# A pre-norm block with linear attention and a top-k router: first group in two halves, wide comparisons, ranks in halves, x + beta by accumulating transfers, and new orders

## The diff under test

- The first group of x is loaded, normalised, transposed and projected to keys in two halves. The second group's load goes from the head of ScalarE's queue to behind the weights and biases; Wk moves from SyncE's queue to ScalarE's.
- x + beta is no longer added by GpSimd in eight calls. x is loaded a second time, into xb_sb, in four transfers of 512 KB, and four transfers issued by GpSimd add beta to it with an accumulating write.
- Comparisons of the earlier tiles of a batch (J = 0, 1, 2) are one instruction over all later columns where they were two. They then need both halves of the score rows.
- A batch's rank is made in two halves in two banks; the two constant products of each column are done once for four columns. Products on the comparison results go ahead of the partial sums; for batches 2 and 3 four matmuls of zeros stand ahead of the products. Each half has its own mask (drop_first, drop_last).
- The last merge is split in two, and the last 128 KB are stored from ScalarE's queue.
- The four engines' lists and BANK_USES are reordered. Merges 0 to 3 go ahead of the last comparisons on VectorE. A helper scale_y on ScalarE is added but not called, as X1_BY is unchanged.

```diff
+    WIDE = (0, 1, 2, 3)
...
 # SyncE
-                if u != 1:
+                if u == 0:
+                    for h in range(2):
+                        t = TH // 2 * h
+                        sp.dma_start(x_sb[:, t:t + TH // 2, :], x_v[b, :, t:t + TH // 2, :]).then_inc(x0_in[h], 16)
+                elif u != 1:
...
+            for b in range(B):
+                sp.dma_start(xb_sb[:, T * b:T * b + T, :], x_v[b]).then_inc(xb_in[b], 16)
...
 # GpSimd
-            def add_beta(u):
-                a = TH * u
-                pool.wait_ge(x_in[u], 16)
-                if u == 0:
+            def add_beta(b):
+                if b == 0:
                     pool.wait_ge(beta_in, 16)
-                nc.gpsimd.tensor_tensor(xb_sb[:, a:a + TH], x_sb[:, a:a + TH],
-                                        beta_sb[:].unsqueeze(1).to_broadcast([P, TH, D]), ALU.add).then_inc(xb_done, 1)
+                pool.wait_ge(xb_in[b], 16)
+                nc.gpsimd.dma_start(xb_sb[:, T * b:T * b + T], beta_sb[:].unsqueeze(1).to_broadcast([P, T, D]),
+                                    accum_op=ALU.add).then_inc(xb_set[b], 16)
...
             roots1(3)
+            add_beta(0)
+            roots1(4)
+            add_beta(1)
             masks()
-            roots1(4)
-            add_beta(0)
-            add_beta(1)
             add_beta(2)
-            shifts1(3)
+            shifts1(4)
             add_beta(3)
-            shifts1(4)
...
 # ScalarE
-            act.dma_start(x_sb[:, TH:T, :], x_v[0, :, TH:T, :]).then_inc(x_in[1], 16)
             act.dma_start(w_sb[:, 0:P], wq).then_inc(w_in, 16)
+            act.dma_start(w_sb[:, P:2 * P], wk).then_inc(w_in, 16)
             act.wait_ge(bias_zero, 1)
             for n, vec in enumerate((bq, bk, bv)):
                 act.dma_start(bias_rows[0:1, n * P:(n + 1) * P], vec.unsqueeze(0)).then_inc(bias_in, 16)
+            act.dma_start(x_sb[:, TH:T, :], x_v[0, :, TH:T, :]).then_inc(x_in[1], 16)
             act.dma_start(bo_col[:], bo.unsqueeze(1)).then_inc(bo_in, 16)
...
+            act.wait_ge(merged_end, 1)
+            act.dma_start(out_v[B - 1, :, T - TH // 2:T, :], x_sb[:, B * T - TH // 2:B * T, :]).then_inc(out_stored, 16)
...
 # VectorE
-                c0, c1 = (P * (J + 1), HW) if part == 0 else (max(P * (J + 1), HW), T * P)
+                c0 = P * (J + 1) if part == 0 or b in WIDE else max(P * (J + 1), HW)
+                c1 = HW if part == 0 else T * P
...
             constants()
-            bn_x(0)
+            first_stats(0)
+            first_stats(1)
+            first_normalise(0)
             bn_x(1)
-            normalise1(0)
+            first_normalise(1)
+            bn_x(2)
             spread_bo()
-            bn_x(2)
-            bn_x(3)
             normalise1(1)
+            bn_x(3)
...
+            compare_own(3, 0)
             compare(3, 0, 1)
             compare(3, 1, 1)
-            compare_own(3, 0)
+            merge(2)
             compare(3, 2, 1)
             compare(3, 3, 1)
             compare(3, 4, 1)
             compare(3, 5, 1)
+            compare_own(3, 1)
             compare(3, 6, 1)
-            compare_own(3, 1)
-            merge(0)
-            drop(2)
-            merge(1)
-            merge(2)
             merge(3)
+            drop_first(2)
+            drop_first(3)
+            drop_last(2)
             merge(4)
             merge(5)
-            drop(3)
+            drop_last(3)
             merge(6)
             merge(7)
+            merge_end()
...
 # TensorE
+            def zeros(b):
+                o = take(("ra", b))
+                for _ in range(ZEROS):
+                    nc.tensor.matmul(o, idle16[:, 0:P], idle16[:], start=True, stop=True)
...
+            first_columns(2)
             row_sums(2, 0)
             row_sums(2, 1)
-            rank(2)
+            last_columns(2)
+            zeros(3)
+            first_columns(3)
             row_sums(3, 0)
+            first_rows(2)
+            last_rows(2)
             row_sums(3, 1)
-            rank(3)
+            first_rows(3)
+            last_columns(3)
+            last_rows(3)
```

More of the change, by code:

```diff
@@ L118, in preln_linear_attention_mod_ffn @@
         bank = ctx.enter_context(nc.psum_tensor("bank", [P, 8, HW], F32))
+        xb_in, xb_set = [sem(f"xb_in{b}") for b in range(B)], [sem(f"xb_set{b}") for b in range(B)]
+        x0_in = [sem(f"x0_in{h}") for h in range(2)]
         x_in = [sem(f"x_in{b}") for b in range(U)]
@@ L202, in preln_linear_attention_mod_ffn @@
         x1_by_dve = [u for u in range(U) if X1_BY[u] == "G"]
-        x1_by_pool = [u for u in range(U) if X1_BY[u] == "S"]
+        x1_by_pool = [u for u in range(U) if X1_BY[u] in "ST"]
+        scaled_by_act = [u for u in range(U) if X1_BY[u] == "T"]
         n3_by_act = [u for u in range(U) if NORM3[u] == "A"]
@@ L483, in y_stats, with scale_y @@
                 last.then_inc(y_squares_done, 1)
+            def scale_y(u):
+                act.wait_ge(r2_done, u + 1)
+                act.wait_ge(y_full, u + 1)
+                for t in range(TH):
+                    n = TH * u + t
+                    last = nc.scalar.activation(norm_sb[:, n], bank_of(("y", u))[:, t * P:(t + 1) * P], ACT.Copy,
+                                                scale=r2[:, n:n + 1])
+                last.then_inc(y_scaled, 1)
             def copy_xT(u):
@@ L525, in _ @@
+            square_k(0)
+            exp_q_half(1)
             copy_hT(2)
-            square_k(0)
+            copy_hT(3)
+            copy_hT(4)
             square_k(1)
-            copy_hT(3)
             exp_k_half(2)
-            copy_hT(4)
+            exp_k_half(3)
             ln_norms(0)
+            copy_wz()
             seed_norms(0)
+            exp_k_half(4)
             square_seed(0)
-            exp_k_half(3)
+            copy_hT(5)
+            copy_hT(6)
             square_k(2)
-            exp_q_half(1)
@@ L550, in _ @@
+            ln_norms(2)
+            square_k(6)
             exp_q_half(4)
-            normalise1(7)
-            copy_hT(6)
             copy_M(1)
+            exp_q_half(5)
             copy_hT(7)
[L555 to L560, removed]
             seed_norms(2)
             square_seed(2)
+            y_stats(2)
+            exp_k_half(7)
+            square_k(7)
+            norm_sum(0)
@@ L563, in _ @@
+            ln_norms(3)
             exp_q_half(6)
[L564 to L567, removed]
+            seed_norms(3)
+            copy_M(2)
+            square_seed(3)
             copy_xT(0)
-            seed_norms(3)
-            square_seed(3)
+            exp_q_half(7)
             copy_xT(1)
-            exp_q_half(7)
-            copy_M(2)
+            gelu(0, 0)
+            gelu(0, 1)
             copy_s_row(0)
-            gelu(0, 0)
@@ L651, in centre_wo, with first_stats, first_normalise @@
                 nc.vector.tensor_scalar(wo_c[:], wo_sb[:], wo_mean[:, 0:1], None, ALU.subtract).then_inc(wo_set, 1)
+            def first_stats(h):
+                dve.wait_ge(x0_in[h], 16)
+                nc.vector.bn_stats(bn1[:, h, :], pairs(x_sb, h)).then_inc(first_stats_done, 1)
+            def first_normalise(h):
+                dve.wait_ge(first_r_done, h + 1)
+                mean, _ = stats(bn1, 0, TH)
+                for n in range(2 * h, 2 * h + 2):
+                    last = nc.vector.tensor_scalar(norm_sb[:, n], x_sb[:, n], mean[:, n:n + 1], r1[:, n:n + 1],
+                                                   ALU.subtract, ALU.mult)
+                last.then_inc(first_h, 1)
             def bn_x(u):
@@ L822, in _ @@
             bn_x(6)
+            k_half(0)
+            bn_x(7)
+            k_half(1)
             normalise1(2)
+            normalise1(4)
             q_half(0)
[L825 to L827 removed]
             normalise1(5)
@@ L831, in _ @@
             k_half(2)
-            bn_x(7)
+            k_half(3)
+            normalise1(6)
             key_norms(0)
+            k_half(4)
             scale_v(0)
             scale_v(1)
-            k_half(3)
+            centre_wo()
+            key_sums(2)
             q_half(1)
-            centre_wo()
-            k_half(4)
+            key_sums(3)
             mask_vk(0)
-            key_sums(2)
-            key_sums(3)
+            k_half(5)
+            k_half(6)
             q_half(2)
+            key_norms(1)
@@ L875, in _ @@
+            y_stats(3)
+            y_gamma(3)
+            key_sums(7)
+            mask_vk(2)
+            x1_stats(2)
+            residual(3)
+            key_norms(3)
+            q_half(6)
+            q_half(7)
+            y_stats(4)
+            x1_stats(3)
+            y_gamma(4)
+            y_stats(5)
             score_cols(0, 0)
             score_cols(0, 1)
-            x1_stats(2)
-            x1_stats(3)
+            residual(4)
+            y_gamma(5)
             score_cols(1, 0)
@@ L926, in _ @@
             compare(1, 3, 1)
+            y_stats(6)
+            score_cols(4, 1)
+            y_gamma(6)
```

(123 more changed lines are left out.)

367 lines of the change are left out of this document (180 added, 187 removed), and 12 rows, old and new, of the table BANK_USES.

## What the kernel has to compute

```python
# x: (4, 1024, 128); H = 16 heads of DEPTH = 8; every W is 128 x 128
h = layernorm(x)
q = elu(h @ Wq + bq) + 1
k = elu(h @ Wk + bk) + 1
k = k / sqrt(sum(k * k, head) + 1e-6)
v = h @ Wv + bv
out = (q k^T) v per head                     # no softmax
y = h + out @ Wo + bo
x1 = x + layernorm(y) * gamma + beta
g = layernorm(x1)
scores = g @ w_router                        # (4, 1024)
top_idx = top_k(scores, 768)
ffn = g;  ffn[top_idx] = gelu(g[top_idx] @ w_block)
return x1 + ffn
```

## Baseline

| | |
|---|---|
| time, median of 3 runs | 100.13 us (99.97 to 101.6) |
| time of the profiled execution | 101.05 us |
| span of the profiled execution | 99.3 us |
| TensorE (PE) busy | 86.2 us (87%) |
| VectorE (DVE) busy | 88.2 us (89%) |
| ScalarE (ACT) busy | 67.1 us (68%) |
| GpSimd (POOL) busy | 64.9 us (65%) |
| chain of waits: DVE / issue / POOL / DMA | 63% / 12% / 9% / 5% |
| moved by DMA | 4.82 MB |

### Its profile

One profiled execution on the slowest core, in us unless ns is written; L12 is line 12 of the kernel. 1 busy time (PEld: TensorE's weight loads), 2 busy tenths in 40 slices (PEclk: granted clock), 3 DMA queues, 4 the chain that ended last, 5 costly groups with the idle time before them and its releaser, 6 DMA issues.

```text
span 99.3 us, 2631 instructions
## 1 busy us (share of the span) xinstructions
PE 86.2 (87%) x910; PEld 76.4 (77%) x910; DVE 88.2 (89%) x259; ACT 67.1 (68%) x173; POOL 64.9 (65%) x122
## 2 busy tenths in 40 slices
PE   5996999999999999999999999999793959797400
PEld 1345789889989789997999999999692949696400
DVE  4369999999979999999999999999995999999910
ACT  5004699989597578808399775898858685986400
POOL 5087899099914993857989996888989991013000
PEclk9999999999999999999999999999999999957955
DMA  1999400000000000000000000000000000003995
GB/s 43 309 250 298 129 0 0 0 13 0 0 3 0 0 7 0 0 0 0 0 7 0 0 3 0 7 0 0 7 0 0 3 7 0 0 7 106 284 282 176
DMA packets 9763, 4.82 MB, mean 49 GB/s; under 512 B 659, under 2 KB 9750, under 8 KB 9750
## 3 DMA queue, kind: packets, MB, share of 16 engines
q1 hardware_dynamic: 8928, 4.33, 15.7%
q10 hardware_dynamic: 822, 0.33, 1.2%
HBM read 2.56 MB, written 2.10 MB: 47 GB/s over the span
## 4 chain that ended last, share of the span: by engine, by line
DVE 63%; issue 12%; POOL 9%; DMA 5%; ACT 2%; ACTq 2%; DVEq 1%; POOLq 0%
DVE beats L777 9%; DVE beats L789 7%; DVE xb_sb L745 6%; DVE norm_sb L665 5%; DMA bo_col<-in_L_attn_bo_dram 5%; POOL r L328 5%; DVE bn L752 4%; DVE k_sb L678 4%; DVE k_ssq L686 4%; DVE bn L656 4%; DVE bank L725 3%; DVE x_sb L808 3%; DVE bn L718 3%; POOL r L313 3%; DVE qT L671 3%
## 5 line engine op out<-in xcount | busy, mean ns | idle before, releaser
L1033 PEld LDWEIGHTS bank<-w_c,hT 128*128 128x128 f32 x128 | 15.6, 192 | 3.0 <-issue 1.7
L1033 PE MATMUL bank<-w_c,hT 128*128 128x128 f32 x128 | 16.3, 276 | 0.8 <-ACT hT L433 0.8
L343 POOL TENSOR_TENSOR x_sb<-x_sb,xb_sb 128x512 f32<-128x512 f32 x8 | 10.1, 1274 | 6.6 <-ACT x_sb L495 6.6
L777 DVE TENSOR_SCALAR beats<-s_row,s_col 128x512 bf16<-128x512 f32 (+3 forms) x40 | 13.9, 408 | 0.0
L502 ACT ACTIVATE norm_sb<-xb_sb,shift,gain 128x128 f32<-128x128 f32 x32 | 13.1, 496 | 0.0
L1069 PE MATMUL bank<-back,hT 128*128 128x128 f32 x64 | 12.4, 275 | 0.0
L1068 PE MATMUL bank<-M_sb,qT 128*128 128x128 f32 x64 | 12.4, 275 | 0.0
L1108 PE MATMUL bank<-ident,beats 128*128 128x128 bf16 x144 | 10.7, 240 | 0.6 <-DVE beats L777 0.6
L328 POOL TENSOR_TENSOR r<-var,minus_half 128x4 f32<-128x4 f32 x8 | 10.3, 1288 | 0.7
L495 ACT ACTIVATE x_sb<-bank,r 128x128 f32<-128x128 f32 x32 | 9.6, 380 | 1.5 <-DVE s_col L760 1.5
L1108 PEld LDWEIGHTS bank<-ident,beats 128*128 128x128 bf16 x144 | 9.9, 109 | 0.9 <-DVE beats L777 0.7
(11 more groups left out here) (105 smaller groups left out, 221.9 us busy)
## 6 DMA issues: line engine op xcount, KB each, us to landing
out_dram<-x_sb SPq DMA_DIRECT2D x8, 256.0 KB, 3.4
x_sb<-in_L_attn_x_dram SPq DMA_DIRECT2D x7, 256.0 KB, 5.8
x_sb<-in_L_attn_x_dram ACTq DMA_DIRECT2D x1, 256.0 KB, 3.8
w_sb<-in_L_attn_Wk_dram SPq DMA_DIRECT2D x1, 64.0 KB, 3.4
w_sb<-in_L_attn_Wq_dram ACTq DMA_DIRECT2D x1, 64.0 KB, 3.5
w_sb<-in_L_attn_Wv_dram SPq DMA_DIRECT2D x1, 64.0 KB, 3.5
wo_sb<-in_L_attn_Wo_dram SPq DMA_DIRECT2D x1, 64.0 KB, 4.6
beta_sb<-in_L_attn_beta_dram SPq DMA_DIRECT2D x1, 64.0 KB, 3.9
```

The lines of the kernel that those rows point to most:

```text
L777: ins = nc.vector.tensor_scalar(beats[:, b % 2, J, c0:c1], s_row[:, b, c0:c1], s_J, None, ALU.is_le)
L1033: last = nc.tensor.matmul(o[:, t * P:(t + 1) * P], hT[:, u, t * P:(t + 1) * P], w_c[:, vector * P:(vector + 1) * P], start=True, stop=True)
```

## A guess before measuring

VectorE was taken to bound the kernel from about 8 us to the last merge, with only stores after. Gains of 1.0 + 1.5 - 0.3 = 2.2 us, taken from 100.1 us, gave 97.9 us, range 95.6 to 101.0.

## Measured

The edit saved 2.7% of the run time.

The changed kernel takes 97.49 us (97.45 to 97.7, four runs). The kernel before took 100.59 us in its four runs (99.97 to 101.6). The ratio is 0.973, with a 95% interval of 0.9677 to 0.9783: 2.7% faster, between 2.2% and 3.2%. The profiled executions stand at 97.48 us with a span of 95.5 us, and at 101.05 us with a span of 99.3 us: that pair lies 3.6 us apart, 0.9 us more than the ratio gives, so differences read between these two traces are somewhat too large. Ratios compare undisturbed runs alone, so they can differ a little from the quotient of the medians (here 2.7 us are gained, not 3.1), and of the third experiment only one run, of 102.04 us, was undisturbed, while its trace is of another.

What follows compares the result with a forecast made beforehand.

Steps and rivals of the forecast that it cites:

- Price of an instruction: On VectorE, about 0.21 us per instruction whatever its width; twelve comparisons vanish into wider ones, 2.5 us less.
- The four masks and the ninth merge: On VectorE, four more masks at 0.15 us and one more merge instruction at about 0.2 us give back 0.8 us.
- How much of the list's gain reaches the end: VectorE's 1.7 us less work counts only 1.0 us, as the last mask waits for TensorE and ScalarE.
- Behind the last merge: Stores at the end: short queue, last 128 KB on its own queue; 3 us to the end, 1.5 us less.
- The start: The second group's load and the column of bo come later for VectorE: 0.3 us lost.
- GpSimd's additions are worth nothing directly: GpSimd's 10.0 us of additions lie off the path, so removing them gains nothing there directly.
- The strongest way to slower: GpSimd waits for reloaded x, prepares descriptors; VectorE slips some 5 us around 15 to 30 us: about 102.9 us.

Runs made afterwards that it cites:

- the third experiment: The changed kernel with only the accumulating transfers undone: GpSimd adds beta in eight calls again and x is not loaded a second time; 102.04 us.

## Review

### Why the prediction was right in its total, and which steps missed

The forecast was 97.9 us: 1.0 us less of VectorE's list, 1.5 us less behind the last merge and 0.3 us lost at the start, taken from 100.1 us. The measured time is 97.49 us, or 2.7 us less by the ratio of 0.973 (0.968 to 0.978). The range held and the total came out near, but the terms did not. In the two profiled executions, whose spans lie 3.8 us apart, the list brought 4.0 us where 1.0 was forecast, the start lost 1.2 us where 0.3 was forecast, and the tail brought 1.0 us where 1.5 was forecast. Two misses in opposite directions partly cancelled, and that is luck.

- **The main cause.** VectorE's list was nearly without gaps before and after (88.2 us busy of a span of 99.3 us, 85.3 of 95.5), and it reached the last merge 2.8 us earlier (91.95 us where it was 94.8), because it held 2.9 us less work and, behind its first 8 us, 1.65 us less idle time ahead of the last comparison. A third of the result is shown by a run that moved the time: with only the wide comparisons added to the kernel before it took 0.991 (0.987 to 0.994) of its time, 0.9 of the 2.7 us. With only these comparisons undone in the changed kernel it took 0.982 of the time before where the change took 0.973 (the intervals overlap), VectorE was busy 1.5 us longer, and its list, counted from the second group's statistics to the last merge, was 1.43 us longer. TensorE, the other nearly full engine, had only 0.3 us less to do after the change, and the comparisons are VectorE's work.
- **Price of an instruction: mis-sized.** The forecast took 0.21 us for each of twelve instructions, 2.5 us, from a line through the durations of 497 ns (512 columns) and 282 ns (128 columns). Measured: 1.5 us, 0.12 us each. Durations of neighbours overlap (two of 512 columns take 0.87 us together), and what counts is the distance between their starts. The four masks and the ninth merge were over-priced in the same way: behind one another, two masks of the changed kernel start 0.07 us apart (77.49 and 77.56 us), and the last three merge instructions took 1.37 us where the last two took 1.33 us before.
- **How much of the list's gain reaches the end: the wrong sign.** The forecast cut the list's 1.7 us to 1.0, as waits for the last masks would eat the rest. Those waits are there (0.56 and 0.2 us), yet the list gained 4.0 us, more than the forecast's 1.7 us of work. What it left out is what the new order does. With merges 0 to 2 put back behind the last comparison VectorE's list was 0.93 us longer in the trace, by a wait of 1.29 us for a mask and by two merges that took 2.19 us instead of 1.34 beside an addition of GpSimd. With the rank's products put back behind the partial sums, and without the matmuls of zeros, it was 0.95 us longer. Neither shows in the time (0.972 and 0.9725). The forecast also took merge 3 to stand ahead of the last comparison; it stands right behind it.
- **Behind the last merge: the size near, the reason wrong.** 1.5 us were forecast because stores of 256 KB would no longer queue up; 1.0 us was measured (4.5 to 3.55 us). With merges 0 to 2 back behind the last comparison all stores start after 87 us, and the tail is still 3.7 us. So most of it is not the queue. What remains is the split last merge with its store of 128 KB on another queue; this was not tried by itself.
- **The start: forecast far too small.** 0.3 us were forecast for the later load of the second group and of the column of bo. VectorE is idle 1.2 us more in the first 8 us. With the second group's load alone put back at the head of its queue the changed kernel took 96.24 us beside 98.21 us, 2.0 us less by the medians and 1.2 us less by the spans of the traces. The change gives that away, so the rest of it would be worth some 3.9 to 4.7 us by these numbers (2.7 + 1.2 to 2.0).
- **GpSimd's additions are worth nothing directly: right, and only half of it.** With the accumulating transfers alone the kernel before took 1.001 (0.994 to 1.008) of its time. But with the additions put back into the changed kernel it took 102.04 us, in a single run: the new order puts normalisations, which read SBUF, beside them, and four of those took 3.40 us instead of 1.1. So the transfers are less a gain of their own than what this order needs.
- **The strongest way to slower did not come.** GpSimd prepared each transfer in 1.6 to 1.75 us, the transfers landed within a median of 7.2 us, and VectorE's list was idle for only 0.85 us between 8 us and the last comparison. Some normalisations took up to 776 ns instead of 348 beside the preparing.
- **What stays open.** The traces of the parts undone one by one give 1.4, 0.9 and 0.95 us, 3.3 of the list's 4.0 us if they add up, and adding up was not tested. The times show only the comparisons. The transfers alone, the rank's products with the zeros, and the early merges made no difference in time, each within some 0.5 to 0.8 us. Moving one root earlier in the old list took out a wait of 1.2 us, which nothing took back in the trace, and yet the time was 0.999 (0.992 to 1.005) of before. So nearly two thirds of the result rest on single traces and on the account of busy and idle time. The first group in halves and the split last merge were not tried by themselves.

### What to carry to other kernels

Price an instruction on a full engine by the distance between starts in the timeline, not by its mean duration. Where a load stands in its queue can outweigh much work on the engines: the second group's load, moved back ahead of two weights and the biases, brought 1.2 to 2.0 us, as much as the twelve saved comparisons or more. Where times of the same kernel spread by over 1 us, count an engine's list in the trace from a point behind the loads; here that length came out the same to 0.01 us in two traces of one kernel. Before an order is changed, check which VectorE instructions from SBUF to SBUF come to stand beside GpSimd's long additions.

### What the runs showed of the hardware

- While GpSimd adds, a VectorE tensor-scalar instruction from SBUF to SBUF can wait for the whole addition: 1069 ns instead of 286 ns for the centring of Wo, 1314 ns at most instead of 347 ns for a normalisation. Instructions with an input in PSUM keep their time. It works in the other direction too: a GpSimd root of 1.02 us took 2.81 us (at 69.75 us) beside a row of comparisons in the kernel before.
- A predicated copy in SBUF (a merge) is stretched too: beside GpSimd's sum of the branches the longest of the kernel before took 1715 ns, where the median is 724 ns.
- Making descriptors for an accumulating transfer costs less, but is not free: the same centring took 549 ns beside it.
- An accumulating transfer of 512 KB from SBUF to SBUF lands in a median of 7.2 us in the changed kernel, and of 12.2 us with the transfers alone in the old order. In the slices behind the loads the chip moved 93 to 147 GB/s, against some 290 GB/s during the loads in the same trace.
